# Two engines copy transposed attention probabilities: split by head or by half

### What does this kernel compute?

```python
def _L1_attn_ref(x, Q, K, V, W):          # x: 4 x 1024 x 128, Q, K, V: 64 x 128 x 16
    q = jnp.einsum('qdh,bcd->bhcq', Q, x) * sq
    k = jnp.einsum('qdh,bcd->bhcq', K, x) * sq
    v = jnp.einsum('vdh,bcd->bhcv', V, x) * sv
    att = jnp.einsum('bhcq,bhCq->bhcC', q, k) / d_query
    att = jnp.where(causal, att, -jnp.inf)
    p = jax.nn.softmax(att, axis=-1)
    y = jnp.einsum('bhcC,bhCv->bhcv', p, v)
    z = jnp.einsum('dvh,bhcv->bcd', W, y) * (math.sqrt(d_embed / d_value) / num_heads)
    return z
```

### Which lines change?

In steps with i < 4 nothing changes: ScalarE copies head 0's bank, VectorE head 1's. In steps 4 to 7 the engine goes with the bank now: ScalarE copies bank 4 (the first 512 columns) of both heads, VectorE bank 5 (the rest) of both. ScalarE's program in these cases has the copy of head 0's first half, the exponential of head 0, the copy of head 1's first half, the exponential of head 1; before, it had both copies of head 0 and then both exponentials. VectorE's program keeps its order: both masked maxima, then its copies. In `turn_probs` the waits follow the bank.

```diff
--- before.py
+++ after.py
@@ -495,16 +495,22 @@
         def turn_bank(i, hh, q):
             return 4 + (hh if i < GT else q)
 
-        def take_turned(eng, n, i, hh, prev):
-
-            for q in range(1 + i // GT):
+        def copied_by(i, which):
+
+            return ((which, 0),) if i < GT else ((0, which), (1, which))
+
+        def take_turned(eng, n, i, which, prev, part=None):
+
+            for k, (hh, q) in enumerate(copied_by(i, which)):
+                if part is not None and part != k:
+                    continue
                 w = min(GW, (i + 1) * P - q * GW)
                 eng.wait_ge(a["pT"], turned(n, i, hh, q))
-                if q == 0:
+                if k == 0:
 
                     eng.wait_ge(a["pv"], ONE + TB * n + i - 1 + (i == 0 and not prev))
                 to, frm = probsT[:, 2 * (i % 2) + hh, q * GW:q * GW + w], bank(turn_bank(i, hh, q))[:, 0:w]
-                if hh == 0:
+                if which == 0:
                     eng.activation(to, frm, ACT.Copy).then_inc(a["t0_sb"], 1)
                 else:
                     eng.tensor_copy(to, frm).then_inc(a["t1_sb"], 1)
@@ -918,11 +924,11 @@
 
                 def pair(n, p, parity, prev, next_turn):
                     for step in range(TB):
-                        if step:
-                            take_turned(act, n, step - 1, 0, prev)
-                        elif prev:
-                            take_turned(act, n - 1, TB - 1, 0, True)
                         for hh in range(2):
+                            if step and (hh == 0 or step > GT):
+                                take_turned(act, n, step - 1, 0, prev, hh)
+                            elif not step and prev:
+                                take_turned(act, n - 1, TB - 1, 0, True, hh)
                             u = 2 * step + hh
                             act.wait_ge(a["max"], ONE + 2 * TB * n + u + 1)
                             row = probs[:, 2 * (step % 2) + hh, 0:(step + 1) * P]
@@ -1324,17 +1330,9 @@
                     pe.wait_ge(a["exp"], ONE + 2 * TB * n + 2 * i + hh + 1)
                     for q in range(1 + i // GT):
 
-                        before = COPIES_BEFORE[i]
-                        if hh == 1 and i >= GT:
-                            pe.wait_ge(a["t0_sb"], ONE + COPIES * n + before + q + 1)
-                        elif hh == 1 and (i or prev):
-                            pe.wait_ge(a["t1_sb"], ONE + COPIES * n + before)
-                        elif hh == 0 and i == 0 and prev:
-                            pe.wait_ge(a["t1_sb"], ONE + COPIES * n - 1)
-                        elif hh == 0 and 0 < i <= GT and q == 0:
-                            pe.wait_ge(a["t0_sb"], ONE + COPIES * n + before)
-                        elif hh == 0 and i:
-                            pe.wait_ge(a["t1_sb"], ONE + COPIES * n + (before if i == GT else COPIES_BEFORE[i - 1] + q + 1))
+                        before = COPIES_BEFORE[i] + (hh if i >= GT else 0)
+                        if i or prev:
+                            pe.wait_ge(a["t0_sb" if turn_bank(i, hh, q) == 4 else "t1_sb"], ONE + COPIES * n + before)
                         for kk in range(GT * q, min(GT * q + GT, i + 1)):
                             last = pe.transpose(bank(turn_bank(i, hh, q))[:, kk % GT * P:(kk % GT + 1) * P],
                                                 probs[:, 2 * (i % 2) + hh, kk * P:(kk + 1) * P], ident)
```

### What does the profiler show before the change?

One profiled execution on the slowest core, in us unless ns is written; L12 is line 12 of the kernel. 1 busy time (PEld: TensorE's weight loads), 2 busy tenths in 40 slices (PEclk: granted clock), 3 DMA queues, 4 the chain that ended last, 5 costly groups with the idle time before them and its releaser, 6 DMA issues.

```text
span 2251.7 us, 41485 instructions
## 1 busy us (share of the span) xinstructions
PE 1868.5 (83%) x13185; PEld 1123.1 (50%) x13185; DVE 1273.9 (57%) x2775; ACT 1059.5 (47%) x2194; POOL 311.3 (14%) x283
## 2 busy tenths in 40 slices
PE   5888342299889989999999999899999999996545
PEld 3555221022222236666756666666667666665334
DVE  5667889033232335555455556355554555567996
ACT  2333021267766646555446556255563565551211
POOL 2444823100000000000010000000000000002110
PEclk9999765589998899999999999999999999997877
DMA  3000055888877510101101101001001001010000
GB/s 101 1 0 0 4 90 104 105 94 88 98 80 88 57 30 15 27 13 26 27 6 22 26 13 27 15 14 27 21 18 27 14 14 26 13 27 10 14 9 14
DMA packets 77933, 79.24 MB, mean 35 GB/s; under 512 B 4946, under 2 KB 58515, under 8 KB 77700
## 3 DMA queue, kind: packets, MB, share of 16 engines
q1 hardware_dynamic: 77828, 77.89, 22.1%
HBM read 70.06 MB, written 7.60 MB: 34 GB/s over the span
## 4 chain that ended last, share of the span: by engine, by line
PE 61%; DVE 15%; issue 11%; DMA 6%; ACT 3%; POOL 2%; SPq 1%; DVEq 0%; ACTq 0%; POOLq 0%
PE banks L1339 13%; PE banks L1302 13%; PE banks L1317 12%; DMA arena<-wT_dram 6%; PE banks L1259 5%; PE banks L1179 3%; PE banks L1170 3%; PE banks L1262 3%; PE banks L1400 2%; ACT arena L929 2%; DVE arena L320 2%; ACT arena L890 1%; PE banks L1202 1%; SPq L608 1%; DVE arena L530 1%
## 5 line engine op out<-in xcount | busy, mean ns | idle before, releaser
L1658 DVE CUSTOM_DVE_ANT_0 arena<-banks,mod_rows 128x640 f32<-128x640 f32 (+7 forms) x512 | 368.4, 755 | 228.9 <-PE banks L1302 219.3
L929 ACT ACTIVATE arena<-arena 128x640 f32<-128x640 f32 (+7 forms) x512 | 391.9, 770 | 68.5 <-DVE arena L1658 65.7
L1339 PE MATMUL banks<-const,arena 128*128 128x128 f32 x2304 | 363.9, 285 | 6.9 <-ACT arena L929 4.2
L1302 PE MATMUL banks<-arena 64*128 64x512 f32 (+3 forms) x1536 | 323.3, 518 | 35.4 <-DVE arena L530 24.3
L508 ACT ACTIVATE arena<-banks 128x512 f32<-128x512 f32 (+3 forms) x384 | 174.4, 489 | 358.4 <-PE banks L1339 358.4
L1339 PEld LDWEIGHTS banks<-const,arena 128*128 128x128 f32 x2304 | 246.0, 141 | 165.3 <-issue 148.4
L1317 PE MATMUL banks<-arena 128*64 128x128 f32 x4608 | 308.1, 278 | 2.5 <-DVE arena L510 2.2
L510 DVE COPY arena<-banks 128x512 f32<-128x512 f32 (+3 forms) x384 | 202.1, 554 | 179.2 <-PE banks L1339 176.6
L890 ACT ACTIVATE arena<-banks 128x1024 f32<-128x1024 f32 x256 | 247.4, 1022 | 119.0 <-PE banks L1170 116.5
L1317 PEld LDWEIGHTS banks<-arena 128*64 128x64 f32 x4608 | 246.6, 137 | 44.1 <-issue 41.2
L1617 DVE SCALAR_TENSOR_TENSOR arena<-banks,const,arena 128x512 f32 (+1 forms) x128 | 95.3, 750 | 283.8 <-PE banks L1179 200.9
(11 more groups left out here) (171 smaller groups left out, 2086.8 us busy)
## 6 DMA issues: line engine op xcount, KB each, us to landing
arena<-wT_dram SPq DMA_DIRECT2D x64, 512.0 KB, 23.0
mod_rows<-inv_dram SPq DMA_DIRECT2D x64, 256.0 KB, 4.1
arena<-in_qkv SPq DMA_DIRECT2D x34, 192.0 KB, 4.0
arena<-parts_dram SPq DMA_DIRECT2D x48, 128.0 KB, 5.6
parts_dram<-arena SPq DMA_DIRECT2D x8, 384.0 KB, 2.7
x<-in_x SPq DMA_DIRECT2D x4, 512.0 KB, 8.9
wT_dram<-arena SPq DMA_DIRECT2D x8, 256.0 KB, 2.1
out<-x SPq DMA_DIRECT2D x8, 256.0 KB, 2.3
```

The source lines that it names most:

```text
L929: act.activation(row, row, ACT.Exp, bias=neg_max[:, u:u + 1], scale=-1.0, accum_out=denom[:, parity, u:u + 1]).then_inc(a["exp"], 1)
L1302: last = pe.matmul(bank(2 * hh + at // GW)[:, 0:w], q_pair[head, parity, i * P:(i + 1) * P], k_pair[head, parity, at:at + w], start=True, ...
L1339: last = pe.transpose(bank(turn_bank(i, hh, q))[:, kk % GT * P:(kk % GT + 1) * P], probs[:, 2 * (i % 2) + hh, kk * P:(kk + 1) * P], ident)
L1658: dve.tensor_tensor_reduce(out=probs[:, 2 * (step % 2) + hh, 0:w], in0=banks[:, 2 * hh:2 * hh + 2, :].rearrange("p n t -> p (n t)")[:, 0:w ...
```

### How long did it take before?

| what | value |
|---|---|
| median of 3 runs | 2249.28 us (2248.44 to 2253.42) |
| profiled execution: its own time, span | 2253.74 us, 2251.7 us |
| TensorE (PE) busy | 1868.5 us, 83% of the span |
| VectorE (DVE) busy | 1273.9 us, 57% |
| ScalarE (ACT) busy | 1059.5 us, 47% |
| transposes, line 1339 | 2304 matmuls, 363.9 us busy, from 832.6 to 2022 us |
| copies by ScalarE, line 508 | 384, 174.4 us busy, mean 489 ns |
| copies by VectorE, line 510 | 384, 202.1 us busy, mean 554 ns |
| masked maxima, line 1658 | 512, 368.4 us busy |
| exponentials, line 929 | 512, 391.9 us busy |

### What happened to the run time?

Slower: a run takes 0.77% more time than it did.

Over 8 runs of each, the kernel after took 2267.73 us (2258.32 to 2276.67) and the kernel before 2250.86 us (2248.09 to 2253.42): the ratio is 1.0077, with a 95% interval from 1.0055 to 1.0098. The change makes the kernel slower by about 17 us.

The account below looks back on a forecast made before the run. TensorE was taken to set the pace in the long attention steps. A 1.5 us loss less most of 0.37 gave net 1.1 us per pair, 35 us over 32 pairs: 2284, lowered to 2281 us, range 2262 to 2298.

Parts of the forecast that it names:

- Which steps pay: Attention: TensorE waits in steps 5, 6 and 7; for step 7's rows VectorE is idle and copies in time.
- room for the larger copies and for a later second exponential: ScalarE: its share grows but is not full; the second exponential slips, its user comes over 2 us later.
- The size of the stands: Head 1's second-half transposes, steps 5 to 7: TensorE stands about 0.46, 0.38, 0.33 us; 1.5 us per pair with hand-overs.
- a hand-over: After VectorE's copy in steps 5 to 7: perhaps 0.1 us each before TensorE goes on, a guess.
- One mean duration for copies of three widths: VectorE's copies 128, 256 and 384 wide in steps 5 to 7: 0.42 us taken as their mean.
- What comes back: Before the transposes of step 7's rows: most of the loads' 0.37 us stand goes, as VectorE's copies end earlier.
- a deduction for waits that fold into one another: Whole kernel: a little off the 35 us loss, moving the forecast from 2284 to 2281 us.

### Why was the prediction right in direction and too high in size?

**The main cause.** The change made the kernel slower by 17 us (2250.86 to 2267.73) because TensorE now waits for a copy of VectorE that comes late in VectorE's program. In steps 5, 6 and 7 of each pair of heads, VectorE's program has the copy of head 0's second half behind both masked maxima, and head 1's transposes need that bank. TensorE stands there for 0.30, 0.31 and 0.38 us in the pair followed through: 0.99 us per pair, 32 us over 32 pairs. Added up over all pairs in the trace, the stands make 31.3 us. With that one copy moved between the two maxima, and all else as after the change, no such stand is left, the attention stage fell from 1218.2 to 1185.1 us and the kernel took 2241.22 us, where the kernel before took 2246.35 beside it.

**Which steps pay.** It was foreseen that the rows of steps 4 to 6, copied in steps 5 to 7, cost and those of step 7 don't, as VectorE is idle when these are copied. With the split by half in the rows of steps 4 to 6 alone the kernel took 2270.90 us (1.0098 of before), with it in step 7's rows alone 2245.32 us (0.9996). Right.

**ScalarE.** It was said to have room for the larger copies and for a later second exponential. With ScalarE's program left as the change made it and only VectorE's copy moved, the loss went. With the halves exchanged ScalarE had less to copy (168.2 us busy against 208.9), and the kernel took 2344.11 us. Right.

**The size of the stands.** This step failed in size: the forecast took the difference between the end of the second maximum and TensorE's arrival, plus the copy and a hand-over, and got 1.5 us per pair; 0.99 was measured. Three parts of the difference are seen in the rows of the profile after. The end of the accumulator's read-out was taken as the time from which VectorE can copy; the copy starts together with that read-out (both at 1505.96), 0.08 us earlier, which makes 0.24 in three steps. The hand-over from the copy's end to TensorE's next load was guessed at 0.1 us and took 0.05 to 0.06 (from 1506.24 to 1506.30, for one): about 0.13 in three. And the maxima end a little earlier against the transposes than in the kernel before: 0.45, 0.34 and 0.27 us from the start of the transposes to the end of the second read-out, where it was 0.46, 0.39 and 0.34: 0.13. Together that is 0.50 of the 0.51 us. One mean duration for copies of three widths did no harm to the sum, but gave stands that shrink from step to step, where they grow with the width.

The Trainium skill, Perfetto Trace Analysis, section Optimizing Scalar/DVE Operations, says that the write-acknowledgement part of an instruction overlaps with the next one. The trace shows an overlap of that kind: the maximum that starts at 1505.09 and takes 0.95 us ends at 1506.04, and the copy behind it starts at 1505.96. Which part of the instruction overlaps, no row shows. Here it was the start of the read-out, and not its end, from which VectorE could copy.

**What comes back.** The forecast had one gain: before the change TensorE's loads stood for 0.37 us before the transposes of step 7's rows, this was read as the wait for VectorE's two long copies of the row before, and most of it was to go. Rows of the kernel before, from two pairs that follow each other (lines 1302, 1339 and 510 are the scores, the transposes and VectorE's copies):

```profile
1471.44 1.16 DVE L510 COPY arena<-banks 128x512 f32<-128x512 f32 x2 [0.45 <-PE banks L1339]
1471.57 0.30 PEld L1302 LDWEIGHTS banks<-arena 64*128 64x128 f32 x4 [0.17 <-issue]
...
1472.19 0.88 PEld L1339 LDWEIGHTS banks<-const,arena 128*128 128x128 f32 x8 [0.31 <-DVE arena L510]
...
1506.75 1.16 DVE L510 COPY arena<-banks 128x512 f32<-128x512 f32 x2 [0.45 <-PE banks L1339]
1506.88 0.30 PEld L1302 LDWEIGHTS banks<-arena 64*128 64x128 f32 x4 [0.17 <-issue]
```

In the first of these pairs the profile names VectorE's copy for the wait. It can only be the first of the two: with the mean of 0.69 us for this width it ends at 1472.13, and both are over at 1472.60, after the transposes began at 1472.19. In the second pair, where the stand of the loads was 0.37 us, the profile names no copy, and for the matmuls it names ScalarE's exponential. That was not what they waited for: after the change these transposes start at 1517.42, while the second exponential of step 7 runs from 1516.91 to 1518.05. With only step 7's rows split by half, so that the row before was split by head again, the stand was back (0.38 us).

From the start of the scores to the start of these transposes the second pair took 0.67 us before (1506.88 to 1507.55) and 0.42 after (1517.00 to 1517.42), 0.25 less. In the first it was 0.62 before and 0.54 after (1480.86 to 1481.40), only 0.08 less. Added up over all 32 pairs this stretch was 39.1 us before and 33.8 after: 5.3 us, 0.17 per pair. With VectorE's copy of head 0 moved between the maxima it was 32.7, so 6.4 of the 8.5 us by which that kernel's stage is shorter than before lie here. The mechanism was right, with one copy in place of two. The size was 0.17 us per pair where most of 0.37 was forecast.

**The sum.** In the second pair, the start of step 4's scores to that of the next pair's first scores took 17.08 us before (1489.80 to 1506.88) and 18.02 after (1498.98 to 1517.00), 0.94 more; less the 0.25 that come back that is 0.69 us. Over all 32 pairs, from the start of the transposes of step 4's rows to that of step 7's rows, the traces add up to 410.7 us before and 435.9 after: 25.2 us or 0.79 per pair, close to the 24.6 us by which the stage got longer. The forecast had 1.1 per pair and 35 us, then 32 after a deduction for waits that fold into one another, which no run measures by itself. That the measured time lies in the range is in part luck: the stands were put too high by 0.51 us per pair and the gain by 0.20, and the second error took back some of the first.

The medians differ by 17 us, with an interval of 12 to 22, and the stage in the profiles by 24.6. One execution of each kernel is profiled, so the difference between these figures stays open. In the 8 runs after, the longest (2276.67 us) had the lowest mean granted clock, 0.913, and the shortest (2258.32 us) had 0.922, the highest.

### What carries over to other kernels?

When a PSUM bank is handed from one user to the next, look at what stands ahead of the emptying copy in its engine's program, not at how full that engine is: here VectorE was busy for 55% of the span, and the place of one copy in its order cost 32 us. With that copy put between VectorE's two maxima the loss was gone, and the kernel took 2241.22 us where the kernel before took 2246.35. In this kernel it paid to put the emptying copy as early in the program as its data allow, between two long instructions. The Trainium skill, Perfetto Trace Analysis, section Matmuls, wants independent groups of matmuls to rotate through PSUM banks so that emptying one overlaps the next; with the halves exchanged, VectorE taking the first bank of both heads, the wait came already at the first bank and the matmuls stood for 1.05, 0.99 and 0.92 us in one pair. These stands show what is left when the emptying comes too late for that.

### What did the runs show of the hardware that was not expected?

VectorE's copy behind a maximum with an accumulator started together with the 0.08 us read-out of that accumulator and not after it: at 1505.96, 1510.58 and 1515.91 us in the profile after, with no idle time in front of it. TensorE's wait for that copy cost 0.05 to 0.06 us from the copy's recorded end to the next weight load, in the same three places.
